# Two layers of cross-attention in a fused kernel: score products of two heads at separate rows of the array, values of four heads in one step, a third buffer of turned probabilities

**Profile.** How to read it: one execution, slowest core, us unless ns; L and a number is a source line. 1 busy time by engine, 2 the same in 40 slices (tenths; PEclk the granted TensorE clock), 3 DMA queues, 4 the chain that set the end, 5 groups by cost and what they waited for, 6 DMA issues and landing times.

```text
span 113.3 us, 2321 instructions; the slowest of 8 cores (111.6 to 113.4 us)
## 1 busy us (share of the span) xinstructions
PE 95.6 (84%) x832; PEld 81.5 (72%) x833; DVE 78.2 (69%) x216; ACT 73.8 (65%) x143; POOL 62.9 (55%) x70
## 2 busy tenths in 40 slices
PE   2991699779999979795688999966999999995990
PEld 2980589657667957684576766855799999995990
DVE  5403654998896776988858973654799978797231
ACT  2211716699999949598569977989743998622310
POOL 6800720140088579592289996055307999999500
PEclk9999769999999999999999999999999999999999
DMA  3998999999999999589970000000000000000001
GB/s 83 236 190 257 348 305 281 305 343 387 370 316 331 341 322 338 135 283 289 301 264 3 6 0 3 6 0 0 0 0 0 0 6 0 0 0 0 3 6 46
DMA packets 4332, 17.29 MB, mean 153 GB/s; under 512 B 864, under 2 KB 1376, under 8 KB 3040
## 3 DMA queue, kind: packets, MB, share of 16 engines
q1 hardware_dynamic: 3888, 16.35, 46.5%
q10 hardware_dynamic: 432, 0.79, 2.3%
HBM read 17.00 MB, written 0.13 MB: 151 GB/s over the span
## 4 chain that ended last, share of the span: by engine, by line
PE 35%; DVE 21%; POOL 15%; ACT 11%; DMA 8%; issue 4%; POOLq 1%; SPq 1%; DVEq 0%; ACTq 0%
POOL moe_lo L356 15%; DMA w_all<-in_v_w 8%; PE ps L1052 7%; PE ps L1041 7%; PE ps L1187 5%; PE ps L966 4%; PE ps L960 3%; ACT probs L513 3%; PE ps L1031 2%; ACT moe_hi L579 2%; PE ps L954 2%; PE ps L996 2%; POOLq L77 1%; PE ps L975 1%; DVE pT L808 1%
## 5 line engine op out<-in xcount | busy, mean ns | idle before, releaser
L356 POOL TENSOR_TENSOR moe_lo<-moe,moe_hi 128x704 fp32r<-128x704 f32 (+2 forms) x10 | 17.3, 1756 | 9.7 <-DVE small L932 5.3
L975 PE MATMUL ps<-ident_b 128*128 128x128 bf16 x250 | 18.5, 234 | 2.1 <-POOL ident_b L295 2.1
L975 PEld LDWEIGHTS ps<-ident_b 128*128 128x128 bf16 x250 | 17.0, 107 | 3.1 <-POOL ident_b L295 2.1
L1041 PE MATMUL ps<-ident,probs 128*128 128x128 f32 x64 | 10.4, 285 | 2.0 <-ACT probs L513 1.9
L960 PE MATMUL ps<-w_all,ctxT 128*128 128x256 f32 x32 | 9.0, 430 | 3.3 <-DMA w_all<-in_v_w 3.3
L321 POOL TENSOR_SCALAR ffn_raw<-ffn_raw,small 128x2048 f32<-128x2048 f32 x3 | 5.9, 1976 | 8.1 <-DVE small L705 8.1
L1041 PEld LDWEIGHTS ps<-ident,probs 128*128 128x128 f32 x64 | 6.8, 142 | 4.9 <-ACT probs L513 2.2
L1052 PE MATMUL ps<-pT,v_aug 128*32 128x128 f32 x128 | 10.1, 279 | 0.0
L960 PEld LDWEIGHTS ps<-w_all,ctxT 128*128 128x128 f32 x32 | 6.6, 211 | 4.8 <-issue 3.6
L300 POOL TENSOR_TENSOR small<-small,c_half 128x1 f32<-128x1 f32 x7 | 4.1, 580 | 10.5 <-DVE small L655 6.5
L711 DVE COPY pT<-ps 128x512 f32<-128x512 f32 x11 | 7.6, 688 | 2.4 <-PE ps L1041 2.1
(11 more groups left out here) (224 smaller groups left out, 257.9 us busy)
## 6 DMA issues: line engine op xcount, KB each, us to landing
moe<-in_moe SPq DMA_DIRECT2D x4, 1088.0 KB, 17.3
ffn_raw<-in_moe SPq DMA_DIRECT2D x2, 1088.0 KB, 8.2
moe<-in_moe SPq DMA_DIRECT2D x2, 960.0 KB, 19.1
w_all<-in_moe SPq DMA_DIRECT2D x1, 1088.0 KB, 13.0
ffn_raw<-in_ffn_g SPq DMA_DIRECT2D x1, 1024.0 KB, 11.9
ffn_raw<-in_ffn_u SPq DMA_DIRECT2D x1, 1024.0 KB, 14.4
ffn_raw<-in_ffn_d SPq DMA_DIRECT2D x1, 1024.0 KB, 17.5
wide<-in_wide SPq DMA_DIRECT2D x1, 640.0 KB, 16.3
```

Source lines behind the costliest of these rows:

```text
L356: ins = g.tensor_tensor(moe_lo[j][n], moe_raw[j][n], moe_hi[j][n], ALU.subtract)
L975: m.matmul(bank(b, P), ident_b[:, :], ident_b[:, :], start=True, stop=True)
L1041: ins = m.transpose(ps[:, PT_BANK + p % 2, n * P:(n + 1) * P], probs[:, (p % 3) * 512 + n * P:(p % 3) * 512 + (n + 1) * P], ident[:, :])
```

**Timings so far.**

- median of three runs: 115.52 us (115.5 to 118.31)
- profiled execution: own time, span: 115.23 us, 113.4 us
- busy share of the span: PE 84%, DVE 69%, ACT 65%, POOL 55%
- chain that ended last: PE 35%, DVE 21%, POOL 15%, ACT 11%, DMA 8%, issue 4%
- first score product to normalized output, layer 0: 19.32 to 35.04 us
- the same, layer 1: 57.96 to 72.62 us
- last part of POOL in the chain: from 85.48 us

**Computes.**

```python
def attention(q, k, v):                          # layer 0, NH = 16, HD = 16
    scale = 1.0 / jnp.sqrt(jnp.asarray(HD, q.dtype))
    scores = jnp.einsum('bqhd,bkhd->bhqk', q, k) * scale
    probs = jax.nn.softmax(scores, axis=-1)
    return jnp.einsum('bhqk,bkhd->bqhd', probs, v)
...
q = _w8a8_linear(x, wq, bq).reshape(B, N, H, D).transpose(0, 2, 1, 3)      # layer 1
scores = jnp.einsum('bhnd,bhld->bhnl', q, k) * inv_sqrt_d + mask[:, None]
attn = jax.nn.softmax(scores, axis=-1)
o = jnp.einsum('bhnl,bhld->bhnd', attn, v)
return _w8a8_linear(o.transpose(0, 2, 1, 3).reshape(B, N, C), wo, bo)
...
x = x + tanh(g_xattn[0]) * L0_xattn(layernorm(x), ctx);  x = x + tanh(g_ffn[0]) * L0_ffn(layernorm(x))
x = x + tanh(g_xattn[1]) * L1_xattn(layernorm(x), ctx, mask);  x = x + tanh(g_ffn[1]) * L1_moe(layernorm(x))
```

**Modification.**

- The queries of a pair are no longer spread over a tile with zeros. They stay in one tile of 128 columns, rows 0 to 63 for one head and 64 to 127 for the other, and each head's score product runs over its own 64 rows at its own row position of the array, into a bank of its own. Two pairs of banks replace three banks; the scores of two pairs are issued ahead.
- The queries of a half are copied from PSUM by one engine over 128 partitions, two pairs by VectorE and the rest by ScalarE, instead of by both, 64 partitions each. The zeroing of the query tile goes.
- The products with the values are issued for four heads at a time, at four column positions, after every second pair.
- The turned probabilities have three buffers. In layer 0 VectorE copies the last pair too; before, ScalarE did, after its sum over a weight.
- The output is turned and normalized in one step for all heads.
- Copies and small work move: the range of the int8 weights from the first attention to two places behind it, the turned output weights and their scales from ahead of the second attention into it, a weight sum of PE from pair 5 to pair 7, and the order of some rounding on ScalarE and GpSimd.

```diff
+PT_BUFS = 3
...
-        pT = sb("pT", 2 * 2 * S)
+        pT = sb("pT", PT_BUFS * 2 * S)
...
-        S_BANK, PT_BANK, KV_BANK, V_BANK, K0_BANK, HQ_BANK = 3, 6, 0, 6, (0, 7), 4
-        PV_BANK, O_BANK = (1, 1, 2, 0), (5, 5, 5, 4)
-        WSUM_BANK = (1, 0, 3)
+        PT_BANK, KV_BANK, V_BANK, K0_BANK, HQ_BANK = 6, 0, 6, (0, 7), 4
+        S_BANK, QS_BANK, PV_BANK, O_BANK = ((4, 5), (2, 3)), ((1, 2, 1), (1, 7, 6)), (1, 1, 0, 4), 5
+        WSUM_BANK = (1, 5, 3)
...
-            return p in ((7,), (1, 3, 5, 7))[layer]
+            return p in ((), (1, 3, 5, 7))[layer]
...
+        def probs_turned(p, n=4, first=0):
+            at = p % PT_BUFS * 2 * S + first * P
+            return pT[:, at:at + n * P]
...
-            def query_stacks(layer, halves=(0, 1)):
-                for half, h, first, last in QS_BY_ACT[layer]:
-                    if half not in halves:
-                        continue
-                    part = slice(h * PITCH, (h + 1) * PITCH)
-                    act.wait_ge(sem(f"qs_ps{layer}"), half + 1)
-                    a.copy(QS_h[part, 4 * half + first:4 * half + last, h],
-                           ps[part, 1 + half, first * P:last * P].rearrange("p (n q) -> p n q", q=P)).then_inc(sem(f"QS{layer}_{half}_{first}"), 1)
+            def query_stacks(layer, half):
+                act.wait_ge(sem(f"qs_ps{layer}"), half + 1)
+                first = 4 * half or 2
+                a.copy(QS[:, first * P:4 * (half + 1) * P], bank(QS_BANK[layer][half + 1], (4 * (half + 1) - first) * P)).then_inc(sem(f"QS{layer}_act"), 1)
 
             key_stacks(0, (0, 1))
             act.wait_ge(sem("ld_gates"), 16)
             a.activation(gates[:, :], gates[:, :], ACT.Tanh).then_inc(sem("gates_ready"), 1)
-            query_stacks(0, (0,))
+            query_stacks(0, 0)
...
-                    query_stacks(0, (1,))
-                if 1 <= p <= UP_PIECES:
-                    weight_sum(1, "ffn_u", p - 1, UP_PIECES)
+                    query_stacks(0, 1)
+                if 2 <= p <= UP_PIECES + 1:
+                    weight_sum(1, "ffn_u", p - 2, UP_PIECES)
...
-                if p >= 2:
-                    act.wait_ge(sem("pv"), layer * PAIRS + p - 1)
-                a.copy(pT[:, (p % 2) * 512:(p % 2 + 1) * 512], bank(PT_BANK + p % 2)).then_inc(sem(f"pT_act{layer}"), 1)
+                if p >= PT_BUFS:
+                    act.wait_ge(sem("pv"), layer * QUADS + (p - PT_BUFS) // 2 + 1)
+                a.copy(probs_turned(p), bank(PT_BANK + p % 2)).then_inc(sem(f"pT_act{layer}"), 1)
...
-                evacuate(layer, PAIRS - 1)
+                if evacuated_by_act(layer, PAIRS - 1):
+                    evacuate(layer, PAIRS - 1)
 
             attention(0, beside_layer_0)
+            act.wait_ge(sem("pT_ps"), PAIRS)
+            weight_sum(2, "ffn_d")
             ternary_sign(1)
-            weight_sum(2, "ffn_d")
...
             def weights_turned(x):
 
                 act.wait_ge(sem("w8T_ps"), x + 1)
-                b = W8_BANK[x]
-                a.copy(l1w[:, x * KC * D:(x + 1) * KC * D], ps[:, b, 0:D].bitcast(BF16)).then_inc(sem("l1w"), 1)
-                if x:
-                    a.activation(sw_row[:, D:2 * D], ps[:, b, D:2 * D], ACT.Copy, scale=gates[:, 1:2]).then_inc(sem("sw_row"), 1)
-                else:
-                    a.mul(sw_row[:, 0:D], ps[:, b, D:2 * D], -HD ** -0.5).then_inc(sem("sw_row"), 1)
+                a.copy(l1w[:, x * KC * D:(x + 1) * KC * D], ps[:, W8_BANK[x], 0:D].bitcast(BF16)).then_inc(sem("l1w"), 1)
 
             weights_turned(0)
+            a.mul(sw_row[:, 0:D], ps[:, W8_BANK[0], D:2 * D], -HD ** -0.5).then_inc(sem("sw_row"), 1)
             preload(ACT.Exp)
             key_stacks(1, (0, 1, 2, 3))
             a.mul(row["q1_b"], row["q1_b"], -HD ** -0.5).then_inc(sem("q1_b_scaled"), 1)
             turned_int8(2, 6)
-            weights_turned(1)
             query_hi(1)
-            query_stacks(1)
-            attention(1, lambda p: None)
+            query_stacks(1, 0)
+            query_stacks(1, 1)
+            def beside_layer_1(p):
+                if p == 1:
+                    weights_turned(1)
+                if p == 3:
+                    a.activation(sw_row[:, D:2 * D], ps[:, W8_BANK[1], D:2 * D], ACT.Copy, scale=gates[:, 1:2]).then_inc(sem("sw_row"), 1)
+            attention(1, beside_layer_1)
...
-            for h in range(2):
-                v.memset(QS_h[h * PITCH:(h + 1) * PITCH, :, 1 - h].bitcast(F32), 0.0)
...
-            def turned_query_stacks(layer, halves=(0, 1)):
-                for half, h, first, last in QS_BY_DVE[layer]:
-                    if half not in halves:
-                        continue
-                    part = slice(h * PITCH, (h + 1) * PITCH)
-                    dve.wait_ge(sem(f"qs_ps{layer}"), half + 1)
-                    v.tensor_copy(QS_h[part, 4 * half + first:4 * half + last, h],
-                                  ps[part, 1 + half, first * P:last * P].rearrange("p (n q) -> p n q", q=P)).then_inc(sem(f"QS{layer}_{half}_{first}"), 1)
-            turned_query_stacks(0, (0,))
+            def turned_query_stacks(layer):
+                dve.wait_ge(sem(f"qs_ps{layer}"), 1)
+                v.tensor_copy(QS[:, 0:2 * P], bank(QS_BANK[layer][0], 2 * P)).then_inc(sem(f"QS{layer}_dve"), 1)
+            turned_query_stacks(0)
...
                 for quad in (2, 3):
-                    if quad == 3:
-                        beside(PAIRS)
-                    dve.wait_ge(sem("pv"), layer * PAIRS + 2 * quad + 2)
+                    if quad == 3 and not evacuated_by_act(layer, PAIRS - 1):
+                        evacuate(layer, PAIRS - 1)
+                    dve.wait_ge(sem("pv"), layer * QUADS + quad + 1)
                     v.tensor_copy(o_t[:, quad * P:(quad + 1) * P], bank(PV_BANK[quad], P)).then_inc(sem("o_t"), 1)
-                normalize(layer, 0, QUADS - 1)
-                normalize(layer, QUADS - 1, QUADS)
-            def normalize(layer, first, last):
-                dve.wait_ge(sem("o_ps"), 2 * layer + (2 if last == QUADS else 1))
-                part = slice(4 * first, 4 * last)
-                o = bank(O_BANK[first]).rearrange("p (h c) -> p h c", c=VP)[:, part]
-                link(v.reciprocal(rden[:, part], o[:, :, HD]))
-                v.tensor_tensor(heads(o_tok)[:, part], o[:, :, 0:HD], rden[:, part].unsqueeze(2).broadcast_to([P, 4 * (last - first), HD]),
-                                ALU.mult).then_inc(sem("o_tok"), 1)
+                dve.wait_ge(sem("o_ps"), layer + 1)
+                o = bank(O_BANK).rearrange("p (h c) -> p h c", c=VP)
+                link(v.reciprocal(rden, o[:, :, HD]))
+                v.tensor_tensor(heads(o_tok), o[:, :, 0:HD], rden.unsqueeze(2).broadcast_to([P, NH, HD]), ALU.mult).then_inc(sem("o_tok"), 1)
...
-                if p == 1:
-                    turned_query_stacks(0, (1,))
                 if p == 7:
                     weight_scales(1)
-                if p == PAIRS:
-                    largest_weights(0)
-                    order.after(largest_weights(1))
-                    link(v.tensor_scalar(w8s, wam, 1.0 / 127.0, Q8_EPS, ALU.mult, ALU.max))
-                    v.reciprocal(w8r, w8s).then_inc(sem("w8_scale"), 1)
-            def largest_weights(x):
+            def weights_range(x):
+                part = slice(2 * x, 2 * x + 2)
                 dve.wait_ge(sem("ld_l1"), 16)
-                return order.mark(v.tensor_reduce(wam[:, 2 * x:2 * x + 2], raw_l1[:, 2 * x * D:2 * (x + 1) * D].rearrange("p (c n) -> p c n", c=2),
-                                                  AX.X, ALU.max, apply_absolute_value=True))
+                link(v.tensor_reduce(wam[:, part], raw_l1[:, 2 * x * D:2 * (x + 1) * D].rearrange("p (c n) -> p c n", c=2),
+                                     AX.X, ALU.max, apply_absolute_value=True))
+                link(v.tensor_scalar(w8s[:, part], wam[:, part], 1.0 / 127.0, Q8_EPS, ALU.mult, ALU.max))
+                v.reciprocal(w8r[:, part], w8s[:, part]).then_inc(sem("w8_scale"), 1)
...
             dve.wait_ge(sem("oT_ps0"), 1)
             v.tensor_copy(turned[:, :], bank(5, D)).then_inc(sem("oT0"), 1)
+            weights_range(0)
...
             ins.then_inc(sem("kn1"), 1)
+            weights_range(1)
...
-                turn(bank(1 + n), qs[:, n * 512:(n + 1) * 512], ident).then_inc(sem(f"qs_ps{layer}"), 1)
+                first = 4 * n
+                if n == 0:
+                    turn(bank(QS_BANK[layer][0], 2 * P), qs[:, 0:2 * P], ident)
+                    first = 2
+                turn(bank(QS_BANK[layer][n + 1], (4 * n + 4 - first) * P), qs[:, first * P:4 * (n + 1) * P], ident).then_inc(sem(f"qs_ps{layer}"), 1)
...
-            for n in range(2):
-                query_stacks(0, n)
+            query_stacks(0, 0)
...
-                    pe.wait_ge(sem(f"QS{layer}_{p // 4}_{2 if p in (2, 3) else 0}"), 2)
+                    pe.wait_ge(sem(f"QS{layer}_dve"), 1)
```

(101 more changed lines are left out.)

**Estimate beforehand.** It took TensorE, by a small margin, to bound both attentions, with the changed loops ending near the old pace. Gains of 0.8 us in layer 0 and 0.4 in layer 1 made 1.2 us: 114.3 us, between 112.8 and 115.8.

**After the run.** New time over old: 1.041, so slower.

The changed kernel took 120.03 us (median of four, 119.58 to 121.2) against 115.51 us: a ratio of 1.041, with an interval of 1.031 to 1.051. It is slower by about 4.5 us.

The account below looks back on a forecast made before the run.

Parts of the forecast that it names:

- the ends of the two attentions: Before and after the pair loops of both layers: all the gain expected, 0.8 us in layer 0 and 0.4 us in layer 1.
- inside the loops: Pair loops of both attentions: almost no gain expected, about 0.05 us for each of 16 pairs at best.
- the length of the ring: Two score buffers: exponential 0.85, turning 0.59, scores 0.12 to 0.24, minimum 0.68; 2.3 us per two pairs plus handoffs.
- the old pace: Attention loops before the change: TensorE 1.39 us per pair; layer 0's exponentials start 1.33 us apart; expected to stay close.
- TensorE's sum: TensorE's cost per pair before the change: turning 0.59, scores 0.24, values 0.56, in all 1.39 us.
- the way to a slower kernel: Both layers: two score banks and held-back values add 0.1 us per pair, 116.6 us; slower by over 2%: chance 0.05.
- TensorE's saving: Both attentions, per pair: scores save up to 0.12 us, values up to 0.28; TensorE comes to about 1.0 to 1.2.
- The end of layer 0: Last values of layer 0: VectorE's copy comes sooner, transposes and normalizing become one step; 0.8 us gain, an estimate.
- The moved weight ranges: Int8 weight ranges moved behind the first attention: claimed to fall into waits, with no cost put on them.
- Layer 1's front: Ahead of layer 1's queries: 0.48 us of scales and part of a copy leave the path; 0.4 us net gain.

**Why the prediction was wrong.**

The forecast was a gain of 1.2 us, from the ends of the two attentions; inside the loops almost nothing was to change. The kernel lost 4.5 us.

**The main cause: two score buffers where there were three.** Each of the 64-row products writes a bank of its own, so that a pair takes two banks, and the scores of only two pairs are held instead of three. From the first to the last exponential the changed kernel takes 0.84 us more in layer 0 and 1.16 in layer 1, the largest part of the 3.35 us that it loses on a core at the full clock. In the kernel before, with nothing else changed, two banks and two pairs of look-ahead cost 2.6 us on a core at the full clock (94.34 us instead of 91.76 from the first score product to the end), 1.1 in layer 0 and 1.45 in layer 1, and a ratio of 1.029 (1.017 to 1.041) in time. The Trainium skill's page "TensorEngine Tiling (Array Packing)", under "Gotcha 1: PSUM Pressure", says that different row tiles write to different PSUM banks and cannot use the same one at once; the kernel's code holds to that, and no run here tried the other way.

**The step that failed: the length of the ring.** The prediction saw that two score buffers make a ring (exponential, turning, scores, minimum, and again the exponential two pairs later) and put 2.3 us and "some handoffs" on it, about 1.3 us per pair, no more than the old pace. It is 2.79 us in layer 1 of the changed kernel, on a core at the full clock:

```profile
67.45 0.91 ACT L514 ACTIVATE probs<-masked_s,nmin 128x256 f32<-128x256 f32 x2 [0.23 <-DVE nmin L725]
...
68.41 0.66 PE L1040 MATMUL ps<-ident,probs 128*128 128x128 f32 x4 [0.34 <-ACT probs L514]
...
69.00 0.39 PE L1028 MATMUL ps<-KS,QS 64*128 64x256 f32 x2
...
69.43 0.42 DVE L725 CUSTOM_DVE_ANT_0 masked_s<-ps,neg_mask 128x256 f32<-128x256 f32 x1 [0.54 <-PE ps L1028]
...
69.78 0.42 DVE L725 CUSTOM_DVE_ANT_0 masked_s<-ps,neg_mask 128x256 f32<-128x256 f32 x1
...
70.24 0.91 ACT L514 ACTIVATE probs<-masked_s,nmin 128x256 f32<-128x256 f32 x2 [0.41 <-DVE nmin L725]
```

The parts, from start to start: exponential to turning 0.96 us, turning to scores 0.59, scores to the first masked minimum 0.43, the two minima to the exponential 0.81. The forecast had 0.85, 0.59, 0.12 to 0.24 and 0.68. It took durations of instructions where the start of the next engine's work was wanted, and the minimum of layer 0 for both layers. And it held the result against the wrong pace: first to last exponential had been 8.74 us for seven steps in layer 1, 1.25 us each, not the 1.39 us of TensorE's sum. Now it is 9.90 us, 1.41 each; in layer 0 9.95 us instead of 9.11. That is 2.00 us in the two loops, where the forecast's sum had nothing. The prediction named two score banks and values held back as the way to a slower kernel, at 0.1 us per pair and 116.6 us in all; it came out at 0.12 us in layer 0 and 0.17 in layer 1. The mechanism was half right: it is the banks; the values of four heads with the third buffer, put into the kernel before with its three banks, made layer 1 1.04 us shorter (13.61 us) and the kernel faster by 0.9% (0.3 to 1.5%).

**TensorE's saving: right, but it only made the loss smaller.** The values of four heads take 0.65 us in the chain of waits, against 1.12 for two pairs. The 64-row scores reach their reader 0.09 us sooner than the 128-row ones (0.43 us from start to start, against 0.52 with two banks and 128 rows). First to last exponential took 10.42 and 10.20 us with two banks alone and 9.95 and 9.90 in the changed kernel, so the rest of the change, the cheaper scores and values and the third buffer among it, gave back 0.47 and 0.30 us; which of them did, no run separates. The other saved time became idle time: in the ring above TensorE waits 0.34 us for the exponential.

**The end of layer 0: a loss where 0.8 us of gain was put.** From the start of the last exponential to the normalized output it took 5.93 us instead of 5.35. VectorE's copy of the last pair did replace ScalarE's late one, but it queued behind the scales of a weight sum, another copy and an output copy, and those scales waited for a small product of TensorE that the change had moved behind the values. With that product issued ahead of the values this stretch is 4.94 us: the moved product cost 0.99 us. Even so it is only 0.41 us shorter than before, half of the 0.8 forecast. The forecast's reason was that ScalarE's copy stood behind a long weight sum, but that cost little: the values behind the copy waited 0.17 us for it. The kernel before, core 0, the turning of the last pair and ScalarE's copy of it:

```profile
31.56 0.65 PE L1041 MATMUL ps<-ident,probs 128*128 128x128 f32 x4
...
32.30 0.65 ACT L501 COPY pT<-ps 128x512 f32<-128x512 f32 x1
```

The copy starts 0.09 us after the end of the turning.

**The moved weight ranges: not into waits.** They were to fall into waits; they cost 0.23 us in the stage up to the first int8 input and 0.80 us in the one up to the rounded hidden row. A two-column scaling on VectorE took 1.24 us beside GpSimd's rounding of 2048 elements and ended 0.02 us after it; the one in the stage before, started later beside such a rounding, took 0.77 us and ended 0.03 us after it. Done one column at a time it took 0.34 us, and the two stages fell by 0.23 and 0.62 us. So 0.85 of the 1.03 us is the wait for GpSimd, not the work. The Trainium skill's "GPSIMD Engine Reference", in "Specifications", says that GpSimd's SBUF interfaces are shared with VectorE and contend with VectorE's two-port modes, and its page "VectorE: DVE Perf Modes", in "Mode 2×_2P — use both read ports for one tensor", asks of that mode that the outermost dimension longer than one be even, or odd and equal for source and destination: the two-column form has such a dimension, the one-column form doesn't, and the trace agrees (1.24 us against 0.34).

**Layer 1's front: right in sign.** Query to first score product fell from 2.26 to 2.08 us and first score product to first exponential from 1.47 to 1.36: 0.29 us of the 0.4 forecast. The weight copies that moved into layer 1 stand where ScalarE had idle time: after the one of 0.56 us it sat idle for another 0.61 us, after the one of 0.45 us for 0.23. So they are not the cause of the longer loop.

**The clock: not in the forecast at all.** The changed kernel falls to the lower clock at the end of layer 0 and in layer 1; the profiled execution before fell on no core there, but on two cores just ahead of layer 1 (2.96 and 3.07 us from query to first score product, instead of 2.26). Stages of core 1 of the changed kernel, end of layer 0 and beyond (window, its length, busy us with counts by engine, granted clock, DMA share, GB/s):

```profile
core 1: us, PE busy (x) PEld busy (x) DVE busy (x) ACT busy (x) POOL busy (x), PEclk, DMA share, GB/s
...
30.00:32.00 2.00, 0.84 (x9) 0.60 (x6) 1.54 (x6) 1.89 (x3) 0.97 (x1) 0.97 1.08 363
32.00:34.00 2.00, 1.52 (x19) 1.17 (x20) 0.63 (x2) 2.00 (x3) 1.38 (x2) 0.50 1.01 314
34.00:36.00 2.00, 2.00 (x16) 1.94 (x15) 0.91 (x4) 1.98 (x2) 0.28 (x1) 0.50 0.98 309
36.00:38.00 2.00, 2.00 (x12) 1.82 (x11) 1.68 (x4) 1.21 (x3) 1.69 (x1) 0.50 1.04 348
38.00:40.00 2.00, 2.00 (x9) 1.67 (x9) 1.09 (x3) 1.73 (x1) 0.00 (x0) 0.82 0.96 344
```

TensorE was busy for 0.84 of 2.00 us while it waited for VectorE's copies, and from 32 us on ran at 0.50, that is at 1.2 GHz, for over 6 us, busy throughout from 34 us on. Such cores took up to 17.79 us for layer 0 and up to 7.03 us for the next stage, against 17.04 and 6.03 on core 3, which kept 2.4 GHz. These falls came behind the loop of layer 0, which took 9.95 or 9.96 us on all eight cores. On the slowest core the longest one came in layer 1:

```profile
62.00:64.00 2.00, 1.73 (x12) 1.21 (x12) 0.71 (x5) 1.49 (x4) 2.00 (x3) 1.00 0.00 0
64.00:66.00 2.00, 1.09 (x6) 0.72 (x4) 1.36 (x7) 1.90 (x5) 2.00 (x4) 0.72 0.00 0
66.00:68.00 2.00, 2.00 (x21) 1.25 (x21) 1.26 (x5) 1.11 (x4) 1.92 (x2) 0.50 0.03 8
...
72.00:74.00 2.00, 2.00 (x9) 1.45 (x9) 0.81 (x4) 1.44 (x4) 0.00 (x0) 0.50 0.00 0
74.00:76.00 2.00, 1.93 (x23) 1.04 (x21) 1.19 (x4) 0.94 (x3) 0.00 (x1) 0.72 0.00 0
```

TensorE was busy for 1.09 of the 2.00 us in which the clock fell; then it stayed at 0.50 to past 74 us, and layer 1 took 18.87 us instead of 15.78. The Trainium skill's "TensorE: Matmul & The Clock Gate", in Part 1, says that the lower clock is the default and activity releases it; the rows agree in that idle time of TensorE came ahead of the fall. But cores 1 and 3 were busy for 1.08 us in the same two microseconds of layer 1 and kept the full clock there. With two score banks alone, where TensorE kept all its work (core 1: busy for 10.56 of the 12 us from 60 us on, against 9.51 on core 1 of the changed kernel), no core fell between 18 and 80 us, although the loops were longer still. With useless products in its waits, seven of eight cores went through layer 0 and the next stage without a longer stage than the others, against two of eight in the changed kernel and three of eight with the scaling one column at a time, which leaves layer 0 as it is. That the idle time is the cause is thus supported, not settled. That the metric is the slowest core's time makes one such stretch count in full. It was worth about 1.2 us of the 4.5, an estimate: what is left beside the 3.35 at the full clock, from different executions.

**What to carry to other kernels.**

Look-ahead is paid for in buffers: when a faster form of an instruction takes more banks, add up the ring from one use of a buffer to its next, from start to start across the engines and not by durations, and hold it against the pace that the loop has now. A small product or scaling moved in an in-order queue moves all that waits for it; follow its reader's queue to the end of the stage. Relieving an engine of work is worth little once another wait ends last, and a TensorE left waiting may be granted the lower clock, as it was here on some cores, which the slowest core pays for.

**What the runs showed of the hardware.**

A VectorE scaling of 128x2 elements in SBUF took 1.24 us beside a GpSimd instruction of 2048 columns and ended 0.02 us after it, while in another run two of 128x1 took 0.34 us together beside the same instruction. Sixteen fp32 instructions of 128x32 weights at four column positions took 0.65 us, not much more than eight at two positions (0.56 us in the chain of waits, 0.63 in the timeline). Two 64-row products at separate rows brought their scores only 0.09 us sooner to the reader than two 128-row products one after the other (0.43 us from start to start, against 0.52).
